# Moving the first mixture-of-experts quads one step earlier beside the attention, with shorter phases

## The edit

The first step with quads (`ZONE`) is 12 instead of 13, so there are nine such steps with 18 quads instead of eight with 16. The phases begin at 5, 7, 9, 11, 13, 15 and 16 batches instead of 6, 8, 10, 12, 14 and 16. Five batches instead of six are placed alone, and pairs follow, (5, 6) to (13, 14), with the last batch alone. The first quads of the phases are quad 0, 3, 7, 11, 15, 19 and 23; before they were 0, 5, 9, 13, 17 and 21. So the group that opens a phase's rows is placed in step 11, 13, 15, 17 and 19, and the quad that first needs it is turned at the beginning of step 13, 15, 17 and 19 and of the first iteration behind the steps; before, groups placed in steps 12, 14, 16 and 18 were needed at the beginning of steps 15, 17, 19 and of the first iteration behind the last step. The expert numbers are loaded into registers in batches that follow the new boundaries, the adjacency ring has four buffers instead of three, and a pair whose payload slots wrap around is written in two pieces. GpSimd's order of sending results (`rows_before`) now has its exception in the last step only.

```diff
--- before.py
+++ after.py
@@ -41,7 +41,7 @@
     def sure(batches):
         return -(-(K * batches * G * N - E * (QUAD - 1)) // QUAD)
 
-    EARLY = [6, 8, 10, 12, 14, NB]
+    EARLY = [5, 7, 9, 11, 13, 15, NB]
     FULL = sure(NB)
     HALVES = FULL - (-(K * T - E * (HALF - 1)) // HALF) - FULL * QUAD // HALF
     NQ = HALVES + (K * T - FULL * QUAD - (HALVES - FULL) * HALF) // P + E - 1
@@ -54,9 +54,10 @@
         return tiles(unit) * P
 
 
-    ZONE = 13
+    ZONE = 12
     STEPS = NB + 5
-    LOADED = [(0, 1)] + [(q, min(q + 4, NQ)) for q in range(1, NQ, 4)]
+    FIRST = sure(EARLY[0])
+    LOADED = [(0, FIRST)] + [(q, min(q + 4, NQ)) for q in range(FIRST, NQ, 4)]
     ROW = D + 2
     TOKEN, SECOND = D, D + 1
     assert N == P and D == P and NB % 2 == 0 and H % P == 0 and E * C + E <= P
@@ -104,7 +105,7 @@
         mask = sb("mask", [P, MASKS, G, N])
         centre = sb("centre", [P, P])
         w_centred = sb("w_centred", [P, D + 1])
-        RING = 3
+        RING = 4
         adj_ring = sb("adj_ring", [P, RING, G, N])
         xT_here = sb("xT_here", [P, G, N])
         filler = sb("filler", [P, 512], BF16)
@@ -242,8 +243,8 @@
         HEAD, SOFT = 3, 10
 
 
-        ALONE = 6
-        GROUPS = [(j, j + 1) for j in range(ALONE)] + [(j, j + 2) for j in range(ALONE, NB - 2, 2)] + [(NB - 2, NB - 1), (NB - 1, NB)]
+        ALONE = 5
+        GROUPS = [(j, j + 1) for j in range(ALONE)] + [(j, j + 2) for j in range(ALONE, NB - 1, 2)] + [(NB - 1, NB)]
 
         def wait(eng, semaphore, value):
             if value > 0:
@@ -299,7 +300,7 @@
             return next((k for k, (start, _) in enumerate(LOADED) if start == quad), None)
 
         def register_of(quad):
-            return 0 if quad == 0 else 1 + (quad - 1) // 4 % 2 * 4 + (quad - 1) % 4
+            return quad if quad < FIRST else FIRST + (quad - FIRST) // 4 % 2 * 4 + (quad - FIRST) % 4
 
         def column(t, reg, c):
             return t[:, bass.ds(reg, 1), c:c + 1].rearrange("p o c -> p (o c)")
@@ -333,8 +334,8 @@
                     sp.dma_start(rows_dram[E * REGION:E * REGION + SPARE * QUAD, :].rearrange("(e p t) c -> p e (t c)", p=P, t=TILES),
                                  pad[:, 0:SPARE].rearrange("p e t c -> p e (t c)")).then_inc(spare_out, 16)
 
-            start_at = [sp.alloc_register(f"row_at{i}") for i in range(9)]
-            of_expert = [sp.alloc_register(f"weights_of{i}") for i in range(9)]
+            start_at = [sp.alloc_register(f"row_at{i}") for i in range(FIRST + 8)]
+            of_expert = [sp.alloc_register(f"weights_of{i}") for i in range(FIRST + 8)]
             for r in range(WR):
                 sp.wait_ge(w_out[r], 16 * E // WR)
             for i in range(NQ):
@@ -359,6 +360,7 @@
                         sp.wait_ge(spare_out, 16)
                 if load_of(i) is not None:
                     start, end = LOADED[load_of(i)]
+                    sp.wait_ge(experts_known, phase_of(end - 1) + 1)
                     sp.load(start_at[register_of(start):register_of(end - 1) + 1], start_i[0:1, start:end])
                     sp.load(of_expert[register_of(start):register_of(end - 1) + 1], expert_i[0:1, start:end])
                 s = i % LOADS
@@ -440,9 +442,7 @@
 
             def rows_before(t):
 
-                if t < ZONE or t == STEPS - 2:
-                    return 0
-                return iterations(t)[0] - 1 if t < STEPS - 2 else iterations(t)[0] - 3
+                return max(iterations(t)[0] - (1 if t < STEPS - 1 else 3), 0) if t >= ZONE else 0
 
             out_next = 0
             for t in range(STEPS):
@@ -573,7 +573,7 @@
                     act.activation(w_parts[:, e % WR, 0], w_raw[:, e % WR], ACT.Copy).then_inc(w_high, 1)
                 copy_x2T(t - 4)
 
-            regs = [act.alloc_register(f"bias_of{i}") for i in range(9)]
+            regs = [act.alloc_register(f"bias_of{i}") for i in range(FIRST + 8)]
             def turned_high(q):
                 act.wait_ge(gT_done, q + 1)
                 wait(act, pre_done, (q - 1) * C)
@@ -711,12 +711,17 @@
                 link(dve.tensor_reduce(row[:, :, 0:m], picked[:, :, 0:m], AX.X, ALU.add))
                 dve.tensor_copy(row_i[:, :, graphs], row[:, :, 0:m])
                 dve.tensor_tensor(gap[:, graphs], first[:, 1, 0:m], first[:, 0, 0:m], ALU.subtract)
-                s = start % SLOTS
                 for j in range(start, end):
                     wait(dve, sent[j % SLOTS], 16 * K * G * (j // SLOTS))
-                dve.tensor_copy(pay[:, s:s + end - start, :, TOKEN], token[:, graphs].rearrange("p (s g) -> p s g", g=G))
-                dve.tensor_scalar(pay[:, s:s + end - start, :, SECOND], key[:, 1, 0:m].rearrange("p (s g) -> p s g", g=G),
-                                  -1.0, float(E), ALU.mult, ALU.add).then_inc(placed, 1)
+
+                runs = [(start, end)] if start % SLOTS + end - start <= SLOTS else [(j, j + 1) for j in range(start, end)]
+                for lo, hi in runs:
+                    slots = slice(lo % SLOTS, lo % SLOTS + hi - lo)
+                    dve.tensor_copy(pay[:, slots, :, TOKEN], token[:, lo * G:hi * G].rearrange("p (s g) -> p s g", g=G))
+                    last = dve.tensor_scalar(pay[:, slots, :, SECOND],
+                                             key[:, 1, (lo - start) * G:(hi - start) * G].rearrange("p (s g) -> p s g", g=G),
+                                             -1.0, float(E), ALU.mult, ALU.add)
+                last.then_inc(placed, 1)
 
             newton_steps = [0]
 
@@ -934,7 +939,7 @@
                     place(n)
                 plan_after(group_ending(t - 6))
 
-            regs = [dve.alloc_register(f"bias2_of{i}") for i in range(9)]
+            regs = [dve.alloc_register(f"bias2_of{i}") for i in range(FIRST + 8)]
             def turned_low(q):
                 if q >= FULL:
                     return
```

## The computation

```python
def gnn(input, adj, W, a):
    h = input @ W
    s = jnp.einsum('bnf,f->bn', h, a1 + a2)
    e = jax.nn.leaky_relu(s, ALPHA)[:, :, None]
    att = jax.nn.softmax(jnp.where(adj > 0, e, NEG), axis=2)
    return jax.nn.elu(jnp.einsum('bij,bjf->bif', att, h))

def ffn(x, Wg, bg, W1, b1, W2, b2):          # E = 8, H = 512, TOP_K = 2
    top_w, top_i = jax.lax.top_k(xf @ Wg + bg, TOP_K)
    top_w = jax.nn.softmax(top_w, axis=-1)
    w_dense = jnp.sum(jax.nn.one_hot(top_i, E) * top_w[..., None], axis=1)
    for e in range(E):
        h = jax.nn.gelu(xf @ W1[e] + b1[e], approximate=False)
        out = out + w_dense[:, e:e + 1] * (h @ W2[e] + b2[e])

x = x + gnn(layernorm(x), adj, W, a)
x = x + ffn(layernorm(x), Wg, bg, W1, b1, W2, b2)
```

## Where the time went without the edit

| | before |
|---|---|
| median of 3 runs | 491.0 us (488.65 to 491.84) |
| the profiled execution | 489.0 us, span 487.3 us |
| mean granted TensorE clock | 0.915 |
| TensorE busy | 380.5 us (78% of the span) |
| VectorE, ScalarE, GpSimd busy | 293.8, 283.1, 293.4 us |
| chain of waits, by engine | PE 56%, DVE 24%, DMA 5%, issue 5%, ACT 4%, POOL 1% |
| load of 256 KB of x, issue to landing | 4.5 us (median of 16) |

### One profiled run, no edit

How to read it: one execution, slowest core, us unless ns; L and a number is a source line. 1 busy time by engine, 2 the same in 40 slices (tenths; PEclk the granted TensorE clock), 3 DMA queues, 4 the chain that set the end, 5 groups by cost and what they waited for, 6 DMA issues and landing times.

```text
span 487.3 us, 8895 instructions
## 1 busy us (share of the span) xinstructions
PE 380.5 (78%) x1968; PEld 276.3 (57%) x1968; DVE 293.8 (60%) x1336; ACT 283.1 (58%) x666; POOL 293.4 (60%) x317
## 2 busy tenths in 40 slices
PE   4766879776869999999999988799999999970000
PEld 3444757554656767667666645466578888860000
DVE  4778788889675976866756555432322333336891
ACT  2778465667677676866774432344445566654551
POOL 6223577775372277777777777777777743343561
PEclk9989597999889999999999988999999999995555
DMA  6785833322864453464664473579867798908992
GB/s 185 216 295 200 262 97 93 94 92 83 265 199 120 151 164 120 163 194 144 185 207 115 119 273 114 167 269 265 287 184 200 223 274 234 283 30 246 356 366 72
DMA packets 84516, 92.65 MB, mean 190 GB/s; under 512 B 8792, under 2 KB 64256, under 8 KB 84464
## 3 DMA queue, kind: packets, MB, share of 16 engines
q1 hardware_dynamic: 76048, 74.69, 50.9%
q0 software_dynamic: 8416, 17.38, 10.0%
HBM read 62.30 MB, written 29.75 MB: 189 GB/s over the span
## 4 chain that ended last, share of the span: by engine, by line
PE 56%; DVE 24%; DMA 5%; issue 5%; ACT 4%; POOL 1%; SPq 1%; ACTq 1%; DVEq 0%; POOLq 0%
PE bank L1178 22%; PE bank L1163 7%; PE bank L1167 4%; PE bank L1169 4%; PE bank L1170 4%; DVE x_all L1016 3%; DMA y_buf<-y_dram 3%; PE bank L1189 3%; PE bank L1148 3%; DVE upto L685 2%; DVE stats L863 1%; DMA x_all<-in_x_dram 1%; DVE x_all L841 1%; PE bank L1102 1%; DVE xe L835 1%
## 5 line engine op out<-in xcount | busy, mean ns | idle before, releaser
L437 POOL DMA_INDIRECT y_dram<-y_sb,dest x135 | 129.6, 960 | 70.7 <-issue 34.1
L468 POOL DMA_INDIRECT rows_dram<-pay,row_i x128 | 124.7, 974 | 63.3 <-issue 36.6
L593 ACT ACTIVATE act_h<-bank,b_cols 128x512 f32<-128x512 f32 (+2 forms) x212 | 110.7, 531 | 78.6 <-PE bank L1170 45.1
L1178 PE MATMUL bank<-act_h,w_now 128*128 128x512 f32 (+2 forms) x424 | 146.6, 447 | 7.2 <-DVE yT L962 7.1
L1178 PEld LDWEIGHTS bank<-act_h,w_now 128*128 128x128 f32 x424 | 71.4, 192 | 26.0 <-issue 9.6
L970 DVE COPY y_sb<-bank 128x512 f32<-128x512 f32 (+2 forms) x53 | 26.3, 497 | 52.2 <-PE bank L1189 52.2
L1167 PE MATMUL bank<-xT_hi,w_now 128*128 128x512 f32 x100 | 50.1, 501 | 9.1 <-issue 8.2
L962 DVE TENSOR_SCALAR yT<-bank,b_cols 128x512 f32<-128x512 f32 (+2 forms) x53 | 29.5, 557 | 41.3 <-PE bank L1178 38.6
L1163 PE MATMUL bank<-xT,w_small 128*128 128x128 f32 (+1 forms) x224 | 49.8, 320 | 2.3 <-ACT act_h L593 2.2
L1169 PE MATMUL bank<-xT_lo,w_now 128*128 128x512 f32 x100 | 40.4, 404 | 0.4 <-DVE xT_lo L943 0.2
L1170 PE MATMUL bank<-xT_hi,w_now 128*128 128x512 f32 x100 | 40.3, 403 | 0.0
(11 more groups left out here) (155 smaller groups left out, 705.5 us busy)
## 6 DMA issues: line engine op xcount, KB each, us to landing
w_now<-in_L_ffn_W_dram SPq DMA_DIRECT2D x53, 256.0 KB, 4.5
w_now<-w_dram SPq DMA_DIRECT2D x25, 512.0 KB, 4.1
y_buf<-y_dram SPq DMA_DIRECT2D x16, 512.0 KB, 5.2
w_small<-in_L_ffn_W_dram SPq DMA_DIRECT2D x28, 256.0 KB, 3.8
xg<-rows_dram SPq DMA_DIRECT2D x25, 260.0 KB
x_all<-in_x_dram SPq DMA_DIRECT2D x16, 256.0 KB, 4.5
adj_ring<-in_adj_dram SPq DMA_DIRECT2D x16, 256.0 KB, 4.0
w_dram<-y_sb SPq DMA_DIRECT2D x8, 512.0 KB, 4.3
```

Source lines behind the costliest of these rows:

```text
L437: pool.indirect_dma_start(y_dram, bass.IndirectOffsetOnAxis(ap=dest[:, q % DESTS, t:t + 1], axis=0), y_sb[:, q % YS, t, :], None).then_inc ...
L468: pool.indirect_dma_start(rows_dram, bass.IndirectOffsetOnAxis(ap=row_i[:, k, j * G + g:j * G + g + 1], axis=0), pay[:, j % SLOTS, g, :], ...
L593: act.activation(act_h[:, i % 2, c, 0:rows_of(i)], bank[5 + c % 2][:, 0:rows_of(i)], ACT.Gelu, bias=column(b1_cols, which_expert, c)).then ...
L1178: pe.matmul(bank[out_bank(q)][:, 0:rows_of(q)], w2_now[:, q % W2S, c * P:(c + 1) * P], act_h[:, q % 2, c, 0:rows_of(q)], start=c == 0, sto ...
```

## On the chip

Slower: a run takes 5.0% more time than it did.

The changed kernel takes 514.14 us (median of 4 runs, 510.71 to 516.18) against 489.93 us for the kernel before: a ratio of 1.0504, 95% interval 1.0452 to 1.0556. The profiled spans are 511.5 and 487.3 us, 24.2 us apart.

The account below looks back on a forecast made before the run. The prediction took TensorE to set the pace where the change acts. From 491 us it added 28 us for late gathers and subtracted 8 us of gain: 511 us, range 496 to 521.

Parts of the forecast that it names:

- The mechanism: At the shared steps: two more quads beside attention gain 8 us; one step less of lead costs about 28 us.
- The delay: At five phase crossings: TensorE stands still behind a late gather's transpose, 5.5 us on average, about 28 us in all.
- The gain: One attention step becomes a two-quad step and two quads behind disappear: 10.7 + 17.0 - 19.6 = 8 us.
- The wait at one phase: Ahead of a phase's first quad: 11.2 us to spare becomes 8.4 us too late with one step less.
- the shorter first wait: At the first of five crossings: a longer step ahead shortens the wait, helping lower the average to 5.5 us.
- an allowance: Across the five crossings: some sends land sooner, helping lower the assumed average wait to 5.5 us.
- GpSimd kept up: In the shared steps: 32 transfers at 1.26 us make 40 us for two steps, which last 45 or more.
- The other side: At the crossings: earlier sends and gathers, each costing under 1.5 us; about 485 us; faster by over 1% given 0.08.

## Review

### Why the forecast of 511 us held, and which of its terms did not

**The mechanism held.** The forecast was that the change gains a little by carrying two more quads beside the attention, and loses far more because it takes one of the two steps of lead that lay between the placing of a pair of batches and the first quad that needs them. The changed kernel took 514.14 us, 24 us more than before. The main cause is the lost lead: in it TensorE idled 20.8 us in front of five quad transposes, waiting for their gathers. With the same start at step 12, but each quad asking for two batches fewer, so that the lead is two steps again, the kernel took 483.73 us against 489.56 us before, and no gather was late. (That many quads are full with these inputs, not with every routing.) With the start alone put back to step 13 and the new phases kept, it took 488.86 us, the same as before within the interval. So neither the earlier start nor the new phases is slow by itself; the two together are, by 30.1 us in the stretch of quads 0 to 22 (234.3 us against 204.2 us with the lead restored). Against the kernel before, the gain of 5.8 us makes that a net loss of 24 us.

**The delay is paid once a phase, as forecast.** The forecast was one late gather at the first quad of each of five phases, the first of them small. Quads 3, 7, 11, 15 and 19 are the first of their phases, and TensorE waited 0.2, 4.1, 4.3, 7.4 and 4.8 us there and nowhere else. It comes back each time since the next pair can be placed only at the end of a step that had waited. The first costs next to nothing, as forecast, since the step ahead of it is longer: TensorE was ready for quad 3 26.2 us after the first send of its pair, and for quad 7 22.0 us after.

**The gain was sized at 8 us and is 5.8 us.** The forecast subtracted a shared step (19.6 us) from an attention step (10.7 us) and two quads behind at 8.5 us each, a mean over a stretch with slow quads in it. The first quads behind the shared steps take up to 11.6 us each in the kernel before, those after them 7.1 us; with the start at step 12 and the lead restored the first ones were slow too (9.3 to 11.4 us). So what disappears is better priced as two plain quads: 10.7 + 14.2 - 19.6 = 5.3 us, close to the measured 5.8.

**The wait at one phase was sized too large, and a term was left out.** From the end of the last send to rows in place the forecast took 6.3 us, read at quad 9 in the kernel before, and 4.5 us of landing, that of loads of x of nearly the same size. For quad 7 it was 3.6 us to the gather and 2.6 us of landing, 4.6 us less than the 10.8 assumed. The 6.3 us were the longest of four such gaps in the kernel before: ahead of quads 5, 9, 13 and 17 they are 5.7, 6.3, 3.5 and 3.7 us, and in the changed kernel ahead of quads 7, 11, 15 and 19 3.5 to 3.7 us. So the wait that it worked out, 8.4 us, was 4.1 us at quad 7. Taken with the shorter first wait and an allowance, it put 28 us for five phases; the trace has 20.8 us of waiting. What it left out is what a wait does afterwards: the granted clock was 0.52 in the 4 us behind quad 7 and 0.55 behind quad 15. With matmuls on a tile of zeros in the idle time the clock there was 1.00 and the kernel took 508.64 us, some 5 us less. 20.8 us of waiting, about 5 us of clock and about 4 us that no run separated make the 30 us. Of these 4 us, 2.4 lie in the first three quads, ahead of the late gathers, where the clock was 0.50 for 9 us in the changed kernel and 1.00 with the lead restored; their cause is open. The two errors of the term nearly cancelled, 28 us forecast and 30.1 measured, and that is luck: 28 us were forecast for waits that measured 20.8 us, and the term left out filled the gap. The total fitted to 3 us for this reason.

**A step is not of one length.** The forecast held 19.6 us for every shared step. In the kernel before, quads 9, 11, 13 and 15 are 17.9, 17.1 and 17.5 us apart, for the last shared steps have less attention work. GpSimd's train of sixteen sends stays at 20 us, so the wait is longest where it runs beside such steps: 7.4 us at quad 15, for which TensorE was ready 18.8 us after the first send. The two steps between late gathers, forecast at 45 us or more, took 45.0, 43.7 and 41.9 us. GpSimd kept up, as forecast, but its idle time ahead of each train shrank from 8.2 us to 4.7, 3.6 and 1.7 us.

**The other side did not come.** The forecast's rival was that sends and gathers come several microseconds sooner, each wait stays under 1.5 us and the kernel takes 485 us. They did come 4.6 us sooner than assumed, but for quad 7 the chain from the first send to the turn still took 26.2 us (161.57 to 187.72): 19.0 us to the start of the last send, 2.3 us of landing, 1.8 us of register loads, 2.6 us of gather and small gaps. TensorE was ready 22.0 us after the first send.

### What to carry to other kernels

Before starting a consumer one pipeline step earlier, write down for each hand-over how long the serial chain from producer to consumer is (here 26 us, of which 19 are sixteen sends started one after another on one engine) and how many steps of lead remain; in this kernel a lead longer than the chain cost nothing that could be measured, and the shortfall of a shorter one was paid in every period. Read a gap of the chain at every place where it occurs: the forecast took one of four, the longest. When the lead is to be restored, look at the engine that has to do it: with every batch placed and planned alone, a plan of 3.8 us in each step, no gather was late, but VectorE was busy 26 us longer in eight shared steps, TensorE waited 9.9 us for it and ran at a granted clock of 0.93 instead of 0.99. The steps took 21.4 us instead of 18.9 and the kernel 508.34 us. Size the gain by the units that disappear (7.1 us), not by the mean of a stretch (8.5 us).

### What the runs showed of the hardware that was not expected

TensorE's granted clock fell after waits of 4.1 and 7.4 us to 0.52 and 0.55 over the next 4 us, and was 1.00 in the 4 us after those; matmuls on zeros in the wait kept it at 1.00. SyncE's two loads of register values took 1.8 us and lay on the path between the last send's landing and the gather. The gap between the end of the last send and the gather's issue was 6.3 us for quad 9 in the kernel before and 3.6 us for quad 7 in the changed one; the difference is the landing of the last send. In the kernel before it started at 188.81 and SyncE, which waited for it, began its register loads at 193.9, some 5 us later; in the changed one it landed in 2.27 us. The DMA engines were busy 0.56 of the time from 188 to 194 us there, and 0.14 from 180 to 183 us here, but no run tested whether that is the reason.
